# The attention stage of a two-layer cross-attention kernel: 56 of its 64 steps as a register loop instead of straight code

## The chip, the cores and the metric

The kernel runs on one core of a Trainium2 chip. The core has five engines with instruction streams of their own: TensorE (PE; its weight loads are listed as PEld), VectorE (DVE), ScalarE (ACT), GpSimd (POOL) and SyncE (SP), which here only issues transfers. They wait for one another through semaphores. The metric is the time of one execution on the device in microseconds, as the median of the runs.

## The reference

x has 8 batches of 112 tokens with 1024 features, the context 8 batches of 375 keys. All arithmetic is in fp32.

```python
x = x + xattn0(layernorm(x), ctx, Wq, bq, Wk, bk)      # one head, values are ctx itself
x = x + ffn0(layernorm(x), A, B, Wr)                   # LoRA of 4 experts, top 2, softmax gates
x = x + xattn1(layernorm(x), ctx, ctx, mask, wq, wk, wv, wo, 0)
x = x + ffn1(layernorm(x), route_w, A, Bw)             # LoRA of 8 experts, top 1

# xattn1: 32 query heads, 8 key/value heads, 128 features each, rotary positions
scores = einsum('bhqd,bhkd->bhqk', q, k) / sqrt(128)
attn = softmax(scores + mask)
out = einsum('bhqk,bhkd->bhqd', attn, v)
return out.reshape(bs, sq, 32 * 128) @ wo
```

The change concerns xattn1 from the scores on; its q, rotated k and v lie in DRAM by then.

## The kernel before

Stages follow one another, each in a block of its own: queries of layer 0, keys, layer 0, queries of layer 1, attention, and the final layer, which shares the attention stage's block. Between blocks all engines meet at a barrier. Every fp32 product is made from three products of a high and a low part (`split_product`, line 202), which is why most tiles have a `_high` that ScalarE makes by a rounding copy and a `_low` that GpSimd or VectorE makes by subtraction.

The attention stage has 64 steps `s`. Step `s` stands for batch `u = s % 8` and key/value head `g = s // 8`, with its four query heads. The engines run skewed. In step s TensorE (`step` under `block.tensor`) makes the first two score tiles of step s + 1, turns the normalised probabilities of step s (12 transposes, line 1564), makes the first output-projection tile y (`project`, 12 products), the other two score tiles of step s + 1, the second y tile, and the product of probabilities and values (9 products). VectorE adds the mask and takes row maxima (1343, 1347), makes e_p_t_low (1515), adds the two y tiles into an accumulator in SBUF (1505), inverts the row sums and multiplies four score rows by them (1360, 1363), and makes e_o_t_low (1527). ScalarE splits q, k and v, takes the exponentials (1354) and makes e_p_t_high and e_o_t_high. GpSimd makes the low parts of q, k (1319), v (1324) and wo (1481). SyncE issues the loads of q and k three steps ahead, of v two steps ahead and of wo in the first four steps of a head.

Order on an engine is that of the code; between engines it is set by semaphores that only count up. Each wait names a count worked out from s, for example `pe.wait_ge(normed, 4 * s + 4)` ahead of the transposes. Before the change s is a Python number at every step, so the count is a constant in the instruction. The function `known(s)` tells a number from a register; with a register the conditions that hold only for the first steps are taken as the general case. The other stages already have loops over registers (`eng.Fori`): line 547 and 551 in the queries of layer 0, 726 in the keys, 788 in layer 0, 1104 in the queries of layer 1.

Of the kernel before, what the change touches and what calls it, by code (L numbers as in the profile page):

```python
# [18 lines left out]
BATCH, SEQ, DIM = 8, 112, 1024  # L19
# [7 lines left out]
GROUPS, PER_GROUP = 8, 4  # L27
# [1211 lines left out]
def known(s):  # L1239

    return isinstance(s, int)
# [150 lines left out]
def attention_phase(nc, k, first):  # L1392

    with ExitStack() as ctx:
# [4 lines left out]
        STEPS = GROUPS * BATCH  # L1399
# [17 lines left out]

        def steps(eng, step):

            for s in range(STEPS):  # L1420
                step(s, s % BATCH, s // BATCH)

        @block.sync
        def _(sp):
            def load_wo(b, g, early):
                if not (early and b < 2):
                    sp.wait_ge(wo_low, 4 * g + b - 1)
                sp.dma_start(raw_wo[:, b % 2], k.wo1[g, :, :, b * 256:(b + 1) * 256]).then_inc(wo_in[b % 2], 16)

            def step(s, u, g):  # L1430
                last = known(s) and s >= STEPS - 4
                if not (last and s + 3 >= STEPS):
                    first.load_qk(sp, s + 3, (u + 3) % 8, g + (u + 3) // 8)
                if not (last and s + 2 >= STEPS):
                    first.load_v(sp, s + 2, (u + 2) % 8, g + (u + 2) // 8)
                if u < 4:
                    load_wo(u, g, s < 4)

            for q_stored in first.q_stored:
                sp.wait_ge(q_stored, 16 + 16 * HEADS // 2)  # L1440
            steps(sp, step)

        @block.scalar
        def _(act):
            def step(s, u, g):
                last = known(s) and s >= STEPS - 4
                more = not (last and s + 1 >= STEPS)
                if not (last and s + 2 >= STEPS):
                    first.qk_high_part(act, s + 2, (u + 2) % 8)
                for c in range(KEY_TILES):  # L1450
                    act.wait_ge(turned, 3 * s + c + 1)
                    if not (known(s) and s < 1):
                        act.wait_ge(o_acc, s)
                    act.activation(pt[0][:, c, :], p_bank[c][0:KEY_TILE, 0:HALF], ACT.Copy).then_inc(pt_high, 1)
                if more:
                    first.exps(act, s + 1, (u + 1) % 8, (0, 1))
                if more:
                    first.exps(act, s + 1, (u + 1) % 8, (2, 3))
                    first.v_high_part(act, s + 1, (u + 1) % 8)
                act.wait_ge(o_acc, s + 1)  # L1460
                act.activation(ot[0][:, (u // 4) % 2, :, (u % 4) * SEQ:(u % 4 + 1) * SEQ],
                               o_bank[:, 0:HALF].rearrange("p (h t) -> p h t", h=H), ACT.Copy).then_inc(o_high, 1)
                if u < 4:
                    act.wait_ge(wo_in[u % 2], 16 * (2 * g + u // 2) + 16)
                    if not (known(s) and s < 4):
                        act.wait_ge(y_acc, 2 * s - 6)
                    act.activation(wo[0][:, u], raw_wo[:, u % 2], ACT.Copy).then_inc(wo_high, 1)

            steps(act, step)

        @block.gpsimd
        def _(pool):
            def step(s, u, g):
                last = known(s) and s >= STEPS - 4
                if not (last and s + 2 >= STEPS):
                    first.qk_low_part(pool, s + 2, (u + 2) % 8)
                if not (last and s + 1 >= STEPS):
                    first.v_low_part(pool, s + 1, (u + 1) % 8)
                if u < 4:
                    pool.wait_ge(wo_high, 4 * g + u + 1)  # L1480
                    pool.tensor_tensor(wo[1][:, u], raw_wo[:, u % 2], f32(wo[0][:, u]),
                                       ALU.subtract).then_inc(wo_low, 1)
                if known(s) and s < 4:
                    pool.memset(k.yt[:, 2 * s:2 * s + 2, :], 0.0).then_inc(y_zeroed, 1)

            steps(pool, step)
# [313 lines left out]
```

## Time and profile before

| | us |
|---|---|
| median of 3 runs | 1940.21 |
| lowest and highest run | 1937.03, 1944.93 |
| the profiled execution's own time | 1937.03 |
| its span, first to last instruction | 1935.2 |
| TensorE busy | 1852.1 (96%) |
| VectorE busy | 1105.3 (57%) |
| ScalarE busy | 627.5 (32%) |
| GpSimd busy | 622.7 (32%) |

The profile is one execution. Busy time counts instructions that work on data; register operations, branches and semaphore operations are not counted as busy, though a line's own view lists them with their durations (PEldq and DVEq stand for the sequencers of TensorE and VectorE). Matmuls overlap, so their durations add up to more than the time between their starts. Times within the span are us from its start. The granted TensorE clock was 0.985 of full speed over the span and 1.00 in the steps looked at below.

### The profile page before, as it was taken

How to read it: one execution, taken by the hardware profiler on the slowest of the kernel's cores; microseconds unless marked ns; L12 is line 12 of the kernel's file. 1: busy time of each engine (PE TensorE's matmuls, PEld its weight loads, DVE VectorE, ACT ScalarE, POOL GpSimd, SP SyncE). 2: the span in 40 equal slices, each digit the busy share in tenths (PEclk: the TensorE clock that was granted, in tenths of full speed). 3: DMA queues.
4: the chain of work that ended last, by engine and by line, in shares of the span. 5: the costliest groups of instructions: out<-in, count | busy, mean ns of one | idle time of the engine just before them, and what ended most of it. 6: DMA issues, size and time to landing. Idle time of an engine off the chain costs nothing. (4 is left out here: it accounts for less than half of the span.)

```text
span 1935.2 us, 27961 instructions
## 1 busy us (share of the span) xinstructions
PE 1852.1 (96%) x9628; PEld 1666.0 (86%) x9628; DVE 1105.3 (57%) x2473; ACT 627.5 (32%) x1337; POOL 622.7 (32%) x427
## 2 busy tenths in 40 slices
PE   5999999999999999989999998799999999999996
PEld 5998999998677777768999997699999999999984
DVE  6631465554222222235666665877777777777766
ACT  2211211112222222221111112656666566665612
POOL 2323432225222222212222222634434344343413
PEclk9999999999999999999999999899999999999999
DMA  4112432345333333312222224333323233233403
GB/s 121 55 55 76 146 110 91 99 142 150 118 115 114 114 114 113 100 53 85 98 101 98 102 99 143 96 84 86 99 74 97 84 86 99 74 97 84 126 10 96
DMA packets 137965, 188.98 MB, mean 98 GB/s; under 512 B 41320, under 2 KB 107432, under 8 KB 137872
## 3 DMA queue, kind: packets, MB, share of 16 engines
q1 hardware_dynamic: 137872, 187.80, 31.6%
q8 instruction: 52, 0.85, 0.2%
q14 instruction: 41, 0.34, 0.1%
HBM read 141.14 MB, written 46.63 MB: 97 GB/s over the span
## 5 line engine op out<-in xcount | busy, mean ns | idle before, releaser
L202 PE MATMUL bank<-shared_operand_high,w_first_high 128*128 128x448 f32 (+1 forms) x768 | 279.5, 364 | 15.8 <-issue 4.8
L202 PE MATMUL bank<-shared_operand_high,w_first_low 128*128 128x448 f32 (+1 forms) x768 | 278.8, 363 | 0.0
L202 PE MATMUL bank<-shared_operand_low,w_first_high 128*128 128x448 f32 (+1 forms) x768 | 278.7, 363 | 0.0
L1354 ACT ACTIVATE e_scores<-e_scores,e_nmax 112x375 f32<-112x375 f32 x256 | 155.0, 610 | 126.1 <-DVE e_nmax L1347 120.9
L202 PE MATMUL bank<-e_o_t_high,e_wo_high 128*128 128x448 f32 x512 | 192.5, 376 | 1.3 <-DVE e_o_t_low L1527 1.3
L202 PE MATMUL bank<-e_o_t_high,e_wo_low 128*128 128x448 f32 x512 | 187.3, 366 | 0.0
L202 PE MATMUL bank<-e_o_t_low,e_wo_high 128*128 128x448 f32 x512 | 186.7, 365 | 0.0
L279 POOL TENSOR_TENSOR shared_operand_low<-ctx_raw,shared_operand_high 128x752 fp32r<-128x752 f32 x64 | 116.4, 1831 | 210.3 <-ACT shared_operand_high L275 210.3
L202 PEld LDWEIGHTS bank<-shared_operand_high,w_first_high 128*128 128x128 f32 x768 | 145.9, 190 | 27.9 <-issue 5.3
L202 PEld LDWEIGHTS bank<-shared_operand_low,w_first_high 128*128 128x128 f32 x768 | 145.9, 190 | 9.7
L202 PEld LDWEIGHTS bank<-shared_operand_high,w_first_low 128*128 128x128 f32 x768 | 145.7, 190 | 9.8
L1343 DVE CUSTOM_DVE_ANT_0 e_scores<-bank,e_mask 112x375 f32<-112x375 f32 x256 | 139.9, 546 | 12.1 <-PE bank L202 3.0
L1180 POOL TENSOR_TENSOR w_first_low<-aw_weights_then_ctx_rows,w_first_high 128x1024 fp32r<-128x1024 f32 x30 | 72.4, 2414 | 224.4 <-ACT w_first_high L1162 224.4
L1505 DVE TENSOR_TENSOR y_t<-bank,y_t 128x448 f32<-128x448 f32 x128 | 80.0, 625 | 107.3 <-PE bank L202 107.2
L1324 POOL TENSOR_TENSOR e_v_low<-e_raw_v,e_v_high 125x384 fp32r<-125x384 f32 x64 | 65.1, 1017 | 235.6 <-ACT e_v_high L1313 235.6
L202 PE MATMUL bank<-shared_operand_high,w_rest_low 128*128 128x376 f32 x384 | 128.5, 335 | 0.0
L202 PE MATMUL bank<-shared_operand_low,w_rest_high 128*128 128x376 f32 x384 | 128.4, 334 | 0.0
L202 PE MATMUL bank<-shared_operand_high,w_rest_high 128*128 128x376 f32 x384 | 127.9, 333 | 0.2 <-POOL w_rest_low L677 0.2
L275 ACT ACTIVATE shared_operand_high<-ctx_raw 128x752 fp32r<-128x752 f32 x64 | 52.2, 829 | 219.6 <-DMA ctx_raw<-in_ctx_t 201.1
L1162 ACT ACTIVATE w_first_high<-aw_weights_then_ctx_rows 128x1024 fp32r<-128x1024 f32 x30 | 31.8, 1061 | 261.3 <-PE bank L202 242.2
L202 PE MATMUL bank<-w_rest_high,shared_operand_high 128*125 128x512 f32 x288 | 114.2, 396 | 0.0
L202 PE MATMUL bank<-w_rest_low,shared_operand_high 128*125 128x512 f32 x288 | 113.7, 395 | 0.0
(173 smaller groups left out, 4214.8 us busy)
## 6 DMA issues: line engine op xcount, KB each, us to landing
ctx_raw<-in_ctx_t SPq DMA_DIRECT2D x64, 376.0 KB, 3.7
e_raw_wo<-in_wo SPq DMA_DIRECT2D x32, 512.0 KB, 5.5
aw_weights_then_ctx_rows<-in_wq SPq DMA_DIRECT2D x30, 512.0 KB, 3.6
q_rotated<-q_rotated_then_x_rows SPq DMA_DIRECT2D x64, 224.0 KB, 1.9
e_raw_q<-q_rotated SPq DMA_DIRECT2D x64, 224.0 KB, 2.8
k_rotated<-k_rotated_sb SPq DMA_DIRECT2D x64, 188.0 KB, 1.9
e_raw_k<-k_rotated SPq DMA_DIRECT2D x64, 188.0 KB, 2.9
aw_weights_then_ctx_rows<-in_ctx_nat SPq DMA_DIRECT2D x8, 1500.0 KB
```

Source lines behind the costliest of these rows:

```text
L202: mm = pe.matmul(out, stationary[a], moving[b], start=(first and i == 0), stop=(last and i == 2))
L275: act.activation(k.ctx_ring[0][slot][:, 2 * j:2 * j + 2, :], k.c_raw[:, j % 2], ACT.Copy).then_inc(done, 1)
L279: pool.tensor_tensor(k.ctx_ring[1][slot][:, 2 * j:2 * j + 2, :], k.c_raw[:, j % 2], f32(k.ctx_ring[0][slot][:, 2 * j:2 * j + 2, :]), ALU.s ...
L1162: act.activation(k.w_first[0][:, t], k.raw[:, t], ACT.Copy).then_inc(w_high, 1)
L1180: pool.tensor_tensor(k.w_first[1][:, t], k.raw[:, t], f32(k.w_first[0][:, t]), ALU.subtract).then_inc(w_low, 1)
L1324: pool.tensor_tensor(self.v[1][:, t], self.raw_v[:, t], f32(self.v[0][:, t]), ALU.subtract).then_inc(self.v_low, 1)
L1343: dve.tensor_tensor_reduce(self.s_buf[:, t, h, :], self.s_bank[h % 2][0:SEQ, 0:KEYS], self.mask[:, u, :], 1.0, LOWEST, ALU.add, ALU.max, s ...
L1354: act.activation(self.s_buf[:, t, h, :], self.s_buf[:, t, h, :], ACT.Exp, bias=self.nm[:, t, h:h + 1], accum_out=self.total[:, t, h:h + 1] ...
L1505: dve.tensor_tensor(k.yt[:, tile, at:at + HALF], y_bank[t][:, 0:HALF], k.yt[:, tile, at:at + HALF], ALU.add).then_inc(y_added, 1)
```

## The change

The helper that calls each engine's step changes. Before, it calls it 64 times with numbers. Now it calls it four times with numbers, then makes a loop over a register j from 0 to 6 whose body has the eight steps u = 4 to 11 with s = 8j + u, and then calls the last four steps with numbers. The loop is made on each of the five engines. The last four steps are written as before. A second line passes the same condition as before to the load of wo for the first four steps, in a form that a register allows. Nothing else changes; line numbers behind 1421 are 5 higher.

```diff
         def steps(eng, step):
 
-            for s in range(STEPS):
-                step(s, s % BATCH, s // BATCH)
+            for s in range(4):
+                step(s, s, 0)
+            with eng.Fori(0, GROUPS - 1) as j:
+                for u in range(4, 12):
+                    step(8 * j + u, u % 8, j + u // 8)
+            for s in range(STEPS - 4, STEPS):
+                step(s, s % 8, GROUPS - 1)
...
                 if u < 4:
-                    load_wo(u, g, s < 4)
+                    load_wo(u, g, known(s))
```

In the listings, REGISTER_ALU and ISA without operands are register operations. First TensorE, at the transposes of one step and the start of its first y tile (bank6). Before:

```order
L1564 MATMUL bank2<-ident,e_scores 125x112 [waits e_pt_low,e_normed]
L1564 MATMUL bank2<-ident,e_scores 125x112 x3
L1564 MATMUL bank3<-ident,e_scores 125x112 [waits e_pt_low]
L1564 MATMUL bank3<-ident,e_scores 125x112 x3
L1564 MATMUL bank4<-ident,e_scores 125x112 [waits e_pt_low]
L1564 MATMUL bank4<-ident,e_scores 125x112 x3
L202 MATMUL bank6<-e_o_t_high,e_wo_high 128x448 [waits e_y_added,e_wo_low,e_o_low]
```

The same place in the loop's body:

```order
L1564 REGISTER_ALU
L1567 ISA [waits e_normed]
L1569 MATMUL bank2<-ident,e_scores 125x112 [waits e_pt_low]
L1569 MATMUL bank2<-ident,e_scores 125x112 x3
L1567 REGISTER_ALU
L1569 MATMUL bank3<-ident,e_scores 125x112 [waits e_pt_low]
L1569 MATMUL bank3<-ident,e_scores 125x112 x3
L1569 MATMUL bank4<-ident,e_scores 125x112 [waits e_pt_low]
L1569 MATMUL bank4<-ident,e_scores 125x112 x3
L1550 REGISTER_ALU [waits e_o_low]
L1551 REGISTER_ALU [waits e_wo_low]
L202 MATMUL bank6<-e_o_t_high,e_wo_high 128x448 [waits e_y_added]
```

The matrix instructions are the same; the wait for the normalised rows (e_normed) now stands on a register operation ahead of them.

Then VectorE, from the last masked score tile of a step (bank1) over the second y addition (bank7) to e_o_t_low. Before:

```order
L1343 ISA e_scores,e_max<-bank1,e_mask 112x375 [waits e_scored,e_turned]
L1343 ISA e_max 112x1
L1347 TENSOR_SCALAR e_nmax<-e_max 112x1 [waits e_masked]
L1505 TENSOR_TENSOR y_t<-bank7,y_t 128x448 [waits e_y_added,e_y_zeroed,e_y_acc]
L1360 RECIPROCAL e_inv<-e_total 112x4 [waits e_exped]
L1363 TENSOR_SCALAR e_scores<-e_scores,e_inv 112x375 [waits e_inverted]
L1363 TENSOR_SCALAR e_scores<-e_scores,e_inv 112x375 x3
L1527 TENSOR_TENSOR e_o_t_low<-bank5,e_o_t_high 128x4x112 [waits e_o_high]
```

In the loop's body:

```order
L1339 REGISTER_ALU
L1343 ISA e_scores,e_max<-bank1,e_mask 112x375 [waits e_scored,e_turned]
L1343 ISA e_max 112x1
L1347 TENSOR_SCALAR e_nmax<-e_max 112x1 [waits e_masked]
L1509 REGISTER_ALU [waits e_y_zeroed,e_y_acc]
L1510 TENSOR_TENSOR y_t<-bank7,y_t 128x448 [waits e_y_added]
L1360 RECIPROCAL e_inv<-e_total 112x4 [waits e_exped]
L1361 REGISTER_ALU
L1363 TENSOR_SCALAR e_scores<-e_scores,e_inv 112x375 [waits e_inverted]
L1363 TENSOR_SCALAR e_scores<-e_scores,e_inv 112x375 x3
L1532 TENSOR_TENSOR e_o_t_low<-bank5,e_o_t_high 128x4x112 [waits e_o_high]
```

The wait for TensorE's y tile (e_y_acc) has moved to a register operation, and one more stands ahead of the masked tile and one behind the reciprocal. The loop's whole body on VectorE has 283 rows in the listing (each repeated row counted), of which 12 a step are register operations; the body of the key stage's loop (line 694) has 119.

## Rows read from the trace of the kernel before

**Rows 1.** The page, busy us, share of the span, instructions.

```profile
PE 1852.1 (96%) x9628; PEld 1666.0 (86%) x9628; DVE 1105.3 (57%) x2473; ACT 627.5 (32%) x1337; POOL 622.7 (32%) x427
```

**Rows 2.** Chain of waits, attention stage: start us, us, what.

```profile
1257.36 1.30 PE bank L1564 x12
1258.66 8.80 PE bank L202 x45
...
1831.80 1.30 PE bank L1564 x12
```

**Rows 3.** Stretch table: PE, PEld, DVE, ACT, POOL busy us (count), clock, DMA.

```profile
1257.00:1267.00 10.00, 10.00 (x59) 9.45 (x58) 7.70 (x23) 5.74 (x16) 3.12 (x3) 1.00 0.21 60
```

**Rows 4.** Timeline, VectorE: start us, us, line, op, out<-in, idle before.

```profile
1301.49 0.62 DVE L1505 TENSOR_TENSOR y_t<-bank,y_t 128x448 f32<-128x448 f32 x1 [0.30 <-PE bank L202]
...
1304.94 0.62 DVE L1505 TENSOR_TENSOR y_t<-bank,y_t 128x448 f32<-128x448 f32 x1 [1.24 <-PE bank L202]
...
1305.69 1.45 DVE L1363 TENSOR_SCALAR e_scores<-e_scores,e_inv 112x375 f32<-112x375 f32 x4
```

**Rows 5.** Timeline, the same step on the other engines.

```profile
1303.74 0.61 ACT L1354 ACTIVATE e_scores<-e_scores,e_nmax 112x375 f32<-112x375 f32 x1
...
1304.54 0.36 PE L202 MATMUL bank<-e_o_t_high,e_wo_low 128*128 128x448 f32 x1
...
1304.94 1.02 POOL L1324 TENSOR_TENSOR e_v_low<-e_raw_v,e_v_high 125x384 fp32r<-125x384 f32 x1 [2.21 <-ACT e_v_high L1313]
...
1307.43 0.18 PEld L1564 LDWEIGHTS bank<-ident,e_scores 112*125 112x125 f32 x1
```

**Rows 6.** Timeline, the step in which the normalisations end late, and its neighbours.

```profile
1748.66 1.02 POOL L1324 TENSOR_TENSOR e_v_low<-e_raw_v,e_v_high 125x384 fp32r<-125x384 f32 x1 [5.42 <-ACT e_v_high L1313]
...
1749.06 1.81 DVE L1363 TENSOR_SCALAR e_scores<-e_scores,e_inv 112x375 f32<-112x375 f32 x4
...
1750.92 0.18 PEld L1564 LDWEIGHTS bank<-ident,e_scores 112*125 112x125 f32 x1
...
1740.88 0.59 PE L1564 MATMUL bank<-ident,e_scores 112*125 112x112 f32 x4
...
1750.97 0.42 PE L1564 MATMUL bank<-ident,e_scores 112*125 112x112 f32 x2
...
1761.08 0.37 PE L1564 MATMUL bank<-ident,e_scores 112*125 112x112 f32 x2
```

**Rows 7.** Timeline, waits on register operations in loops at 487 and 1004 us.

```profile
487.11 0.43 ACT L893 ACTIVATE c_exp_t<-bank 125x336 f32<-125x336 f32 x1
...
487.67 0.45 PEld L1053 LDWEIGHTS bank<-aw_weights_then_ctx_rows,c_exp_t 125*112 125x112 f32 x2 [5.39 <-issue]
...
1003.67 0.37 PE L202 MATMUL bank<-shared_operand_high,w_first_low 128*128 128x448 f32 x1
...
1004.16 0.62 DVE L736 TENSOR_TENSOR q_straight<-bank,q_rope 128x448 f32<-128x448 f32 x1 [0.93 <-PE bank L202]
```

**Rows 8.** Line 1104's branches (ns min/median/max), and products around one.

```profile
L1104 PEldq COMPARE_BRANCH  x14: 76/208/211, 917.7 to 1170.6; - x14
...
L1104 DVEq COMPARE_BRANCH  x14: 50/56/63, 923.5 to 1176.4; - x14
...
1014.82 0.37 PE L202 MATMUL bank<-shared_operand_high,w_first_high 128*128 128x448 f32 x1
1015.02 0.36 PE L202 MATMUL bank<-shared_operand_low,w_first_high 128*128 128x448 f32 x1
```

**Rows 9.** Transfer queues, 572 to 783 us, then 1241 to 1833: packets, MB, share.

```profile
q8 instruction: 1, 0.02, 0.0%
...
q8 instruction: 27, 0.44, 0.3%
```

**Rows 10.** The page's transfer issues: count, KB each, median us to landing.

```profile
e_raw_wo<-in_wo SPq DMA_DIRECT2D x32, 512.0 KB, 5.5
...
k_rotated<-k_rotated_sb SPq DMA_DIRECT2D x64, 188.0 KB, 1.9
```

## The prediction

> **What bounds the kernel now.** I read the busy shares first. TensorE is busy for 96% of the span [rows 1]. The change touches only the attention stage, 64 steps from about 1202 to 1850 us, so the chain of waits over that stage came next. There each step shows twelve transposes (1.30 us) and 45 products (8.80 us), and no other engine; from the transposes at 1257.36 to those at 1831.80 lie 57 steps, so one takes 574.44 / 57 = 10.08 us [rows 2]. The table by stretches gives VectorE 7.70 us of such a step and GpSimd 3.12 [rows 3]. TensorE alone sets the pace, so a change of control flow costs only where it makes TensorE late.
>
> Then I looked for what is nearly late. In the step from 1297 to 1307 the last product of the second y tile starts at 1304.54 and lasts 0.36, to 1304.90 [rows 5]; VectorE's second y addition starts at 1304.94, and the four row normalisations run from 1305.69 for 1.45 us, to 1307.14 [rows 4]. TensorE loads the first normalised rows as weights at 1307.43 [rows 5]. That leaves 0.29 us. VectorE's other work has more room: it stands idle 0.30 us before the first y addition and 1.24 us before the second [rows 4].
>
> The four normalisations have a second condition. GpSimd's e_v_low starts at 1304.94 and ends at 1305.96, inside the first of them [rows 5]. In one step of the 59 it starts at 1748.66, only 0.40 us ahead of the normalisations at 1749.06 instead of 0.75, and they then take 1.81 us instead of 1.45 [rows 6]. So their end follows the end of e_v_low. That follows the last exponential (ScalarE, 1303.74), which waits for VectorE's last row maximum.
>
> The same late step shows what lateness costs. The normalisations end at 1750.87, the weight load starts at 1750.92, and the transposes start at 1740.88, 1750.97 and 1761.08 [rows 6]: 10.09 and 10.11 us apart, 20.20 for two steps where 2 x 10.08 = 20.16 is the mean. A delay of 0.36 us cost about 0.05.
>
> **The change, part by part.** It removes nothing that works on data: every product, vector operation and transfer stays, in its order. Steps 4 to 59 (56 of them) become seven passes of a loop with eight steps in its body, so there are six jumps back on each of the five engines. It adds register operations that work out what to wait for, and moves some waits onto them.
>
> *TensorE's wait for the normalised rows.* It sat on a weight load, and now sits on a register operation ahead of the transposes. On the weight load the reaction is 0.05 us (1750.87 to 1750.92) [rows 6]. In the register form, in a loop of the layer-0 stage, ScalarE's c_exp_t ends at 487.11 + 0.43 = 487.54 and the weight load follows at 487.67 [rows 7]: 0.13. I take 0.13.
>
> *VectorE's waits.* In the attention stage the y addition follows its product by 0.04 us (1304.90 to 1304.94) [rows 4, 5]. In the loop of the query stage, where the wait sits on a register operation, the product ends at 1003.67 + 0.37 = 1004.04 and the vector operation starts at 1004.16 [rows 7]: 0.12. One exposed register operation on VectorE is thus worth 0.08. Twelve are added per step. Those behind an operation of half a microsecond are hidden by it; three stand behind a short e_nmax and one ahead of each y addition. On the way to the last row maximum one is exposed, since the first score of that pair waits for TensorE anyway. So the last exponential, e_v_low and the end of the normalisations come 0.08 later: 1307.22. The one ahead of the second y addition shifts the start of the normalisations by 0.08 also, beside the same e_v_low, and doesn't add.
>
> *Together.* 1307.22 + 0.13 = 1307.35, before the 1307.43 at which TensorE is free for the load. Spare: 0.08 us. Cost for 56 steps: 0. It can't be below nothing, as in steady steps TensorE waits for nothing that could go. Above, the bound is both y additions, the score pair and TensorE's own form exposed in full, 4 x 0.08 + 0.13 - 0.29 = 0.16 us per step, 56 x 0.16 = 9 us. I take 0, since the late step lost next to nothing with 0.36 us of delay.
>
> *TensorE's jump back.* The branch takes 208 ns in its sequencer, but the products around one (1014.82, 1015.02) start 0.20 us apart, as everywhere in that stage [rows 8]: the queue covers it. Cost 0. If the queue were empty at that point, 6 x about 0.4 = 2.4 us.
>
> *VectorE's jump back.* 56 ns [rows 8] and a few register operations, perhaps 0.4 us (estimate: five at 0.08). It stands behind e_o_t_low (about 0.6 us) and ahead of the idle 0.30. Cost 0 to 0.1 per pass; I take 0.05, 0.3 in all. ScalarE, GpSimd and the queue that issues the loads have more idle time: the stage's loads go out well ahead, at least 10 us, and the largest of them lands in 5.5 us [rows 10].
>
> *Control flow by the skill.* The Trainium skill ("Advanced Engine Details and Errata", Control Flow Timing) puts a compare-and-branch at about 108 ns. By that the six would be 0.6 us if exposed; the trace has 208 on TensorE and 56 on VectorE, and I go by the trace.
>
> **Sum.** The profiled execution took 1937.03 us (span 1935.2 and 1.8 around it). Plus 0 for the steps and 0.3 for the passes is 1937.3. The median of the runs is 1940.21, 3.2 above the profiled one, so the forecast on the median's scale is 1940.5, rounded to 1941.
>
> **Rivals.**
>
> *A. The instructions must be fetched again at each jump back.* Straight code is fetched as it goes: between 1241 and 1833 us the trace has 27 instruction packets on q8 alone [rows 9]. Against this rival: in the second and third passes of the layer-0 loop (572 to 783 us) q8 has a single packet [rows 9], and it belongs to the code behind the loop, so those bodies stayed at hand. For it: the new bodies are larger. TensorE's has 8 x 57 product pairs, 912 instructions without register operations; the key stage's loop has 768. VectorE's has 283 rows in the listing against 119 in the key stage. If VectorE's body no longer stays, it stops for one fetch per jump. The transfers nearest in size land 1.9 us after issue, the largest of the stage after 5.5 [rows 10]. Of these 0.30 is idle time at the y addition and about 0.2 spare further down: 1.4 to 5.0 us lost per jump, 8 to 30 for six, the short transfer being nearer in size. Time: 1949 to 1970; I take 1.7 us per jump, 10 in all, 1951. It begins to cost once the stop exceeds 0.5 us; the kernel is slower by over 0.5% once it exceeds 0.5 + 9.7 / 6 = 2.1.
>
> The Trainium skill ("Runtime: NRT & Kernel Launch", Instruction fetch mechanics) speaks for this rival: a taken branch whose target lies outside the pages held makes the engine wait until that page has been fetched. The packets above fit such paging, but no jump of this trace shows a stop.
>
> *B. The spare 0.08 us isn't there.* One more exposed register operation on the path of the last exponential is enough. At 0.1 us lost per step it gives 56 x 0.1 = 5.6: 1946. For it: 0.08 is the size of one such operation. Against: the late step, where the transposes hardly moved.
>
> *C. The loop helps.* Fetches of straight code could disturb work; one step of 59 came 0.36 us late. But the packets of q8 take 0.3% of the transfer engines' time [rows 9], and that step cost 0.05 us. All such savings together stay under 1 us: 1940. A gain of 0.5% has no wait from which it could come.
>
> **How the numbers follow.** Within 0.5% (9.7 us) a measurement of this kernel can't be told from no change. Chances: forecast 0.64, own range 1937 to 1946; A 0.18; B 0.13; C or something unseen 0.05. Slower by over 0.5%: 0.12 of A, 0.02 of B, 0.01 of the rest, 0.15. Faster: 0.03. Same: 0.82. The range 1936 to 1951 leaves out the upper half of A and small tails.
>
> **What would show it.** In the profile after: steps of 10.08 us from 1257 on, without idle time of TensorE ahead of the transposes (L1569); normalisations that end 0.05 to 0.12 us closer to the load, starting beside an e_v_low that ends later by the same; a gap of at most 0.4 us on VectorE every eighth step. A is right if instruction packets recur in every pass and VectorE or TensorE stops for over 0.5 us every 80 us. B is right if the load of L1569 has "idle before" in nearly every step. I am wrong altogether if a wait other than that for the normalised rows ends last on TensorE, or if the two runs differ outside 1240 to 1810 us.

## The result and the profile after

The changed kernel takes 1973.2 us (median of four runs, 1967.67 to 1980.11), the kernel before 1942.6 (four runs). The ratio is 1.0154, 95% interval 1.0131 to 1.0179: 1.5% or about 31 us slower. Forecast was 1941, range 1936 to 1951. The prediction was wrong.

The page of the changed kernel answers [rows 1]: busy us, share, instructions; the granted clock of TensorE in 40 slices; the two queues that bring instructions (packets, MB, share).

```profile
PE 1869.6 (95%) x9628; PEld 1676.1 (85%) x9628; DVE 1116.1 (57%) x2473; ACT 630.0 (32%) x1337; POOL 623.7 (32%) x427
...
PEclk9999999998999999989999998999999999999998
...
q8 instruction: 29, 0.48, 0.1%
q14 instruction: 52, 0.43, 0.1%
```

TensorE has the same 9628 products but is busy 17 us longer: in places it now runs at a lower clock. q8 brings 29 packets, where the kernel before took 27 in the attention stage alone [rows 9].

The chain of waits, which in [rows 2] was nothing but TensorE, is broken about every 87 us (start us, us, what):

```profile
1316.38 1.30 PE bank L1569 x12
1317.68 7.78 PE bank L202 x39
...
1326.22 4.36 issue
...
1341.17 2.34 PE bank L1569 x12
1343.51 8.61 PE bank L202 x39
```

"Issue" is time in which an engine waits for nothing that the profile shows. VectorE's timeline says which one (start us, us, engine, line, operation, out<-in, idle before it and why):

```profile
1326.06 0.63 DVE L1532 TENSOR_TENSOR e_o_t_low<-bank,e_o_t_high 128x448 fp32r<-128x448 f32 x1
1330.96 0.55 DVE L1343 CUSTOM_DVE_ANT_0 e_scores<-bank,e_mask 112x375 f32<-112x375 f32 x1 [4.28 <-issue]
...
1337.29 3.75 DVE L1363 TENSOR_SCALAR e_scores<-e_scores,e_inv 112x375 f32<-112x375 f32 x4
```

e_o_t_low at 1326.06 is the last vector operation of the loop body, the row maximum at 1330.96 the first. Between them lies the jump back. Line 1422 in the stretch from 1325 to 1332 us (operation, count, ns min/median/max, first and last start):

```profile
L1422 DVEq COMPARE_BRANCH  x1: 68/68/68, 1326.1 to 1326.1; - x1
...
L1422 DVEq FUSED_REGOPS  x1: 98/98/98, 1330.6 to 1330.6; - x1
```

The branch itself takes 68 ns, but the next register operation starts 4.4 us later. At the six jumps back the first row maximum has 4.28, 3.72, 3.64, 3.77, 3.96 and 3.59 us of such idle time before it. The seventh time, when the branch falls through, there is none. ScalarE, GpSimd and SyncE go on 0.25 to 0.30 us behind their jumps, TensorE without a gap in its products.

What a stop costs is read from the transposes, once in each step:

```profile
1326.32 1.46 PE L1569 MATMUL bank<-ident,e_scores 112*125 112x112 f32 x12
1341.17 2.34 PE L1569 MATMUL bank<-ident,e_scores 112*125 112x112 f32 x12 [2.67 <-DVE e_scores L1363]
1352.97 1.46 PE L1569 MATMUL bank<-ident,e_scores 112*125 112x112 f32 x12
1363.04 1.46 PE L1569 MATMUL bank<-ident,e_scores 112*125 112x112 f32 x12
```

Starts 14.85, 11.80 and 10.07 us apart: two steps are 6.5 us longer than 2 x 10.08. For the other five jumps the same two steps are 7.2, 5.8, 4.4, 7.4 and 5.8 us longer, together 37 us; the spans differ by 1970.4 - 1935.2 = 35.2. All other steps from the sixth on have the period of before, 10.06 and 10.09 in turn. So the whole loss lies at the six jumps.

A stop of 4 us costs 6 us, so something adds to it. The normalisations at 1337.29 take 3.75 us instead of 1.45 [rows 4]. Beside them on GpSimd:

```profile
1337.54 1.04 POOL L1324 TENSOR_TENSOR e_v_low<-e_raw_v,e_v_high 125x384 fp32r<-125x384 f32 x1 [6.06 <-ACT e_v_high L1313]
1338.60 1.18 POOL L1319 TENSOR_TENSOR e_q_low<-e_raw_q,e_q_high 128x448 fp32r<-128x448 f32 x1
1339.74 1.08 POOL L1319 TENSOR_TENSOR e_k_low<-e_raw_k,e_k_high 128x376 fp32r<-128x376 f32 x1
```

The normalisations end at 1341.04, 0.22 us behind e_k_low (1340.82). In a steady step only the tail of e_v_low lay beside the first of them [rows 5]. Last, the table by stretches (busy us of PE, PEld, DVE, ACT, POOL, then granted clock, share and GB/s of the transfers):

```profile
1341.00:1342.00 1.00, 0.83 (x6) 0.84 (x7) 1.00 (x4) 0.11 (x1) 0.00 (x0) 0.88 0.27 82
1342.00:1345.00 3.00, 3.00 (x13) 2.83 (x12) 2.54 (x9) 2.43 (x6) 0.00 (x0) 0.50 0.54 143
```

After TensorE has been idle for 2.67 us, its granted clock is 0.50 (1.2 instead of 2.4 GHz), from shortly before 1342 to shortly after 1345, and the twelve transposes take 2.34 us instead of 1.46. This part of the loss varies. TensorE idles 2.61 to 2.67 us at every one of the six jumps, and the second of the two steps is longer by 1.7, 2.9, 1.7, 0.1, 2.9 and 1.7 us: at five jumps the clock falls, at the fourth, after 2.64 us of idle time, it stays at 1.00.

### The profile page after: what moved, and what is told of

It reads as the page before. It is cut to its first block and busy times, and to the rows that moved or that the text cites. A ratio compares the mean times of both kernels' runs of the same rounds, so it can differ in the third digit from the quotient of the medians.

```text
span 1970.4 us, 30192 instructions
## 1 busy us (share of the span) xinstructions
PE 1869.6 (95%) x9628; PEld 1676.1 (85%) x9628; DVE 1116.1 (57%) x2473; ACT 630.0 (32%) x1337; POOL 623.7 (32%) x427
## 5 line engine op out<-in xcount | busy, mean ns | idle before, releaser
L1569 PE MATMUL bank<-ident,e_scores 112*125 112x112 f32 x768 | 104.1, 290 | 28.7 <-DVE e_scores L1363 28.7
L1569 PEld LDWEIGHTS bank<-ident,e_scores 112*125 112x125 f32 x768 | 100.8, 204 | 32.3 <-issue 18.8
L1363 DVE TENSOR_SCALAR e_scores<-e_scores,e_inv 112x375 f32<-112x375 f32 x256 | 118.1, 521 | 2.2
```

Source lines behind the costliest of these rows:

```text
L1363: dve.tensor_scalar(self.s_buf[:, t, h, :], self.s_buf[:, t, h, :], self.inv[:, t, h:h + 1], None, ALU.mult).then_inc(self.normed, 1)
L1569: mm = pe.transpose(p_bank[c][0:KEY_TILE, h * SEQ:(h + 1) * SEQ], s_buf[:, t, h, c * KEY_TILE:(c + 1) * KEY_TILE], k.ident[0:SEQ, 0:SEQ])
```

## The experiments

Edits are shown in part; "..." marks lines left out. Each kernel shares its runs of the kernel before with those sent at the same time: 1938.9 us for the first four, 1938.6 for pause to no_memset, 1940.4 for shifted and act_long_13. "Instructions" of a loop body are rows of the trace in one pass.

**1. Whose loop is it?** dve_straight: in the changed kernel, VectorE alone is straight again.

```
+        def straight(eng, step):
+            for s in range(STEPS):
+                step(s, s % BATCH, s // BATCH)
...
-            steps(dve, step)
+            straight(dve, step)
```

> The changed kernel, but VectorE's 64 steps are straight code again; the other four engines keep the register loop. Theory (each jump back of VectorE's loop stops its sequencer for some 4 us, since its body of 330 instructions is fetched anew, and the step behind adds what TensorE then idles and runs at the lower clock): no step longer than 10.3 us between steps 5 and 59, 1938 to 1946 us, ratio to before 0.998 to 1.003. Rival (register loops or waits against registers cost it in general, or TensorE's own jump back of 0.21 us does): most of the 31 us stays, 1960 to 1973 us.

Measured: 1940.3 us, ratio 1.000 (0.998 to 1.002). Steps 5 to 59 take 10.06 to 10.17 us. The loops of the other four engines cost nothing that can be measured.

dve_alone is the mirror: the same edit on the four others, VectorE stays in the loop.

> The mirror of the former: only VectorE runs the 56 steps as the loop of 7 passes, the other four engines as straight code. Theory: the same six stops of 3.7 to 4.4 us on VectorE, 1968 to 1976 us, and instruction packets that recur once or more in every pass; the packets of TensorE's straight code make no difference. Rival (the loss needs TensorE's or ScalarE's loop): 1940 to 1950 us.

Measured: 1976.0 us, ratio 1.0175 (1.013 to 1.022), with a stop at each of the six jumps. The first of them, in its timeline:

```profile
1335.01 0.63 DVE L1536 TENSOR_TENSOR e_o_t_low<-bank,e_o_t_high 128x448 fp32r<-128x448 f32 x1
1339.04 0.55 DVE L1343 CUSTOM_DVE_ANT_0 e_scores<-bank,e_mask 112x375 f32<-112x375 f32 x1 [3.40 <-issue]
```

Undoing the part and doing the part alone agree: the loss is VectorE's jump back. A price of the loops, or of the register waits, on the other four engines is ruled out.

**2. The jump, or the length of its body?** dve_small gives VectorE 14 passes of 4 steps, 178 instructions instead of 330.

```
+            with dve.Fori(1, 2 * GROUPS - 1) as i:
+                for n in range(4):
+                    step(4 * i + n, None, 0, n, i)
```

> All five engines in loops, but VectorE's has a body of 4 steps in 14 passes instead of 8 steps in 7 (the half of y_t and of e_o_t is chosen by a register; for every second pass it takes the mask of another batch, a part of the result left wrong). Its body is half as long, some 170 instructions, and jumps back 13 times. Theory (length of the body is the cause): no stop above 0.5 us at any of the 13 jumps, 1939 to 1947 us, the few register operations more included. Rival (a jump back in this place costs 4 us whatever the body's length): 13 stops, 13 times some 5.9 us more than before, about 2017 us; a rival between (the fetched pages matter, not the length): some of the 13 stop.

Measured: 1938.5 us, ratio 0.999 (0.997 to 1.001). It jumps back 13 times, and the next operation follows in 0.3 us each time. Line 1549 is its loop, over the whole run:

```profile
L1549 DVEq FUSED_REGOPS  x14: 85/85/98, 1251.0 to 1776.5; - x14
...
L1549 DVEq COMPARE_BRANCH  x14: 50/56/68, 1292.4 to 1816.6; - x14
```

Over 1330 to 1812 us q14 brings no packet at all. So a jump back in this place is free when the body is short, and so are VectorE's register waits. act_long asks the same of another engine: VectorE straight, and ScalarE's body of 233 instructions (no stop) made longer.

```
+                if not known(s):
+                    for _ in range(14):
+                        act.sem_inc(k.passed, 1)
```

> VectorE straight, the other four in the loop as changed, and ScalarE's loop body lengthened by 14 semaphore increments in each step, put where it idles for 1.4 us between the second and third exponential: 345 instructions instead of 233. Theory (length of the body): ScalarE, whose jump back cost 0.25 us with 233, now stops 3.7 to 4.4 us at each of six jumps; its copy of the turned scores is due some 2.3 us behind the jump, so about 2 us or more of each reaches TensorE: 1953 to 1972 us. Rival (the stop is particular to VectorE or to its place in memory): no stop, 1939 to 1947 us.

Measured: 1970.5 us, ratio 1.016 (1.012 to 1.020). ScalarE now stops behind each jump; e_wo_high at 1327.85 was queued ahead of the jump and covers 1.0 us of it:

```profile
1327.85 1.05 ACT L1479 ACTIVATE e_wo_high<-e_raw_wo 128x1024 fp32r<-128x1024 f32 x1
1331.89 0.58 ACT L1304 ACTIVATE e_q_high<-e_raw_q 128x448 fp32r<-128x448 f32 x1 [3.00 <-issue]
```

The stop is 4.07 us (branch at 1327.58, next register operation at 1331.65), and 3.65 to 4.14 at the other five jumps. It is nothing particular to VectorE.

**3. Where is the limit?** VectorE's instruction packets (on q14, 8 KiB each) come 128 rows apart. I took it that in both stopping kernels one came 4 or 5 rows ahead of the body's end, and that the body must not touch a fourth block of 128 instructions. Two kernels were meant to test this. shifted puts 84 increments ahead of VectorE's stage, which moves the same 330 instructions against the blocks:

```
             dve.sem_inc(y_added, 2)
+            for _ in range(84):
+                dve.sem_inc(k.passed, 1)
```

> The changed kernel with 84 semaphore increments put into VectorE's stream ahead of the attention stage: the loop and its 330 instructions are the same, but lie 84 instructions further on. In the changed kernel VectorE's instruction packets come at rows 128 apart, and one comes 4 rows ahead of the loop's end, so the body touches a fourth block of 128 by 4 instructions; shifted by 84 it lies in three. Theory P (blocks: a body in three blocks of 128 is held, one in four is not): no stop over 0.5 us at the jumps, 1938 to 1950 us with what the increments cost at the head. Theory L (length alone, somewhere between 233 and 330 instructions): six stops of about 4 us as before, 1970 to 1981 us.

Measured: 1985.0 us, ratio 1.024 (1.019 to 1.028), six stops of 3.6 to 4.2 us, and about 10 us for the increments at the head. act_long_13 has 13 increments for each step instead of 14:

> As act_long (VectorE straight, ScalarE's body lengthened), but with 13 increments in each step instead of 14: 337 instructions instead of 345. In act_long a packet came 5 rows ahead of the end of ScalarE's body; with 8 fewer the body ends before that boundary. Theory P (blocks): no stop of ScalarE, 1937 to 1945 us, 27 us less for 8 instructions less. Theory L (length): stops of about 4 us as in act_long, 1966 to 1972 us.

Measured: 1968.6 us, ratio 1.016 (1.012 to 1.020), six stops again. That looks as if the block theory fell in both, but neither kernel tests it, because I had misread the packets.

Inside a body a packet starts shortly after the engine has entered a new block. In the changed kernel the last packet of a pass starts behind row 284 of VectorE's 330, 46 rows ahead of the end; shifted moves it to row 201 and brings another behind row 325, still inside the body. On ScalarE the last one starts behind row 297 of 345 in act_long and behind rows 306 to 325 of 337 in act_long_13. So all four bodies reach into a fourth block.

Five kernels with fewer increments looked for the length instead; each has one time only, beside 1943.1 (the first two) and 1940.7 us for the kernel before:

> As act_long, with 2 increments in each step: ScalarE's body has 249 instructions (it had 233 without a stop, and 337 and 345 with one). Theory (256 instructions are held, two blocks of 128 as the packets bring them): no stop, span near 1936 to 1942 us. Rival (the limit lies elsewhere between 233 and 330): stops of 4 us and 1963 to 1970 us here would put it below 249.

> As act_long, with 4 increments in each step: 265 instructions. Theory (256 held): six stops of some 4 us on ScalarE, 1963 to 1971 us. Rival (the limit lies higher, at most at 330): no stop, 1936 to 1942 us.

> As act_long, with 6 increments in each step: 281 instructions in ScalarE's body; 265 went without a stop, 337 with one. Theory A (the limit is at 256 and some instructions ahead of the last boundary are still at hand, so that it shows within 30 of it): six stops of some 4 us, 1963 to 1971 us. Rival B (the limit is near 320): no stop, 1932 to 1942 us.

> 297 instructions in ScalarE's body. Theory A: six stops, 1963 to 1971 us. Rival B (limit near 320): no stop, 1932 to 1942 us.

> 313 instructions in ScalarE's body. Theory A: six stops, 1963 to 1971 us. Rival B (limit near 320): no stop here either, 1932 to 1942 us.

Measured: 249 instructions 1936.8 us, 265 1932.6, 281 1938.2, 297 1934.9, 313 1975.1. The first two rows are of act_long_8 behind its jump back, the last two of act_long_10:

```profile
1326.58 1.05 ACT L1479 ACTIVATE e_wo_high<-e_raw_wo 128x1024 fp32r<-128x1024 f32 x1
1327.52 0.57 ACT L1304 ACTIVATE e_q_high<-e_raw_q 128x448 fp32r<-128x448 f32 x1
```

```profile
1332.44 1.05 ACT L1479 ACTIVATE e_wo_high<-e_raw_wo 128x1024 fp32r<-128x1024 f32 x1
1336.37 0.58 ACT L1304 ACTIVATE e_q_high<-e_raw_q 128x448 fp32r<-128x448 f32 x1 [2.88 <-issue]
```

The limit is sharp: 16 instructions more bring all six stops and some 35 us (1975.1 against 1940.7 of the kernel before). It lies between 297 and 313 on ScalarE, neither at 256 as I had thought nor near 320. The packets change at the same place. In the pass from 1406.9 to 1487.5 us of act_long_8 and in the pass from 1417.85 to 1503.92 of act_long_10 they are

```profile
q14 instruction: 2, 0.02, 0.1%
```

```profile
q14 instruction: 7, 0.06, 0.2%
```

The two are those of VectorE's straight code, as in dve_straight; so ScalarE fetches nothing in a pass of 297 instructions, and five packets in one of 313.

The last of the five starts behind rows 300 to 302, and in act_long behind 297: a block ends near row 297, where the body of act_long_8 ends too. Every body here that stops on ScalarE or VectorE reaches into a fourth block, and the ScalarE body of 297 does not. What sets the limit thus stays open between two rules that give the same answer in all these runs: the length alone, or the blocks that the body touches. The five packets for a body in four blocks speak for the second, since one block more is fetched than the body lies in. A body of about 320 instructions that starts at the head of a block would tell the two apart.

**4. One price for each jump?** body16: three passes of 16 steps, on all engines.

```
-            with eng.Fori(0, GROUPS - 1) as j:
-                for u in range(4, 12):
-                    step(8 * j + u, u % 8, j + u // 8)
-            for s in range(STEPS - 4, STEPS):
-                step(s, s % 8, GROUPS - 1)
+            with eng.Fori(0, 3) as j:
+                for u in range(4, 20):
+                    step(16 * j + u, u % 8, 2 * j + u // 8)
+            for s in range(STEPS - 12, STEPS):
+                step(s, s % 8, s // 8)
```

> The changed kernel with loop bodies of 16 steps in 3 passes and the last 12 steps straight: two jumps back instead of six, bodies of some 660 instructions on VectorE, 466 on ScalarE and 2040 on TensorE. Theory (a price for each jump, whatever lies beyond the length that is held): VectorE and ScalarE stop about 4 us at both jumps, largely at the same time, 6 to 9 us for each, 1951 to 1959 us; if TensorE's body is now too long as well, up to 8 us more. Rival (the loss goes with the bytes fetched in the loop, not with the jumps): about 1970 us.

Measured: 1948.1 us, ratio 1.0052 (1.003 to 1.007): 9.5 us, or 4.8 for each of two jumps, where six jumps cost 30.6, 5.1 each. In the traces the steps around a jump lose 6.1 us each here and 6.2 in the changed kernel. The price goes with the number of jumps. TensorE's body has 2042 instructions here, and its branch now stops too (ns; the smallest of the three is the branch that falls through, the other two jump):

```profile
L1422 PEldq COMPARE_BRANCH  x3: 79/3497/3989, 1409.3 to 1743.9; - x3
```

In the changed kernel, with 1022 instructions, that branch took 0.21. Yet the weight loads that TensorE had queued go on until 1412.6, and the next one is late by only a quarter of the stop:

```profile
1413.53 0.17 PEld L202 LDWEIGHTS bank<-e_k_high,e_q_high 128*112 128x112 f32 x1 [0.95 <-issue]
```

At the second jump 0.44 us of 3.50 show.

**5. What turns 4 us into 6?** pause is straight code with 50 semaphore increments on VectorE where the loop would jump. It waits for nothing and fetches nothing anew.

```
+                if s in (12, 20, 28, 36, 44, 52):
+                    for _ in range(50):
+                        dve.sem_inc(k.passed, 1)
```

> The kernel before (straight code on all engines) with 50 semaphore increments put into VectorE's stream at the head of steps 12, 20, 28, 36, 44 and 52, where the changed kernel's jumps back stop it: a pause of about 3.5 to 4.5 us at each, without any jump or fetch. Theory (the stop of VectorE is the whole cause, and what follows it, normalisations that now meet GpSimd's work and a lower TensorE clock, comes from any such stop): 5 to 7 us for each, 1967 to 1980 us, and four normalisations of over 3 us in the step behind each. Rival (fetching beside it does a part of the harm): 1955 to 1964 us, near 4 us or less for each.

Measured: 1969.5 us, ratio 1.0176 (1.012 to 1.023): 31 us, as the loop. The first pause is 4.58 us of idle time (4.22 to 4.58 at the six), and the normalisations behind it are slow as well:

```profile
1335.61 0.55 DVE L1343 CUSTOM_DVE_ANT_0 e_scores<-bank,e_mask 112x375 f32<-112x375 f32 x1 [4.58 <-issue]
...
1341.67 3.03 DVE L1363 TENSOR_SCALAR e_scores<-e_scores,e_inv 112x375 f32<-112x375 f32 x4
```

So a stop of this size makes a loss of this size without jump or fetch. That the medians are equal is in part luck. In the traces the six pauses cost 28.6 us and the six jumps 37, though a pause is 4.40 us of idle time in the mean and a stop of the loop 3.83. Of the 8.5 us between them, 5.6 lie in the second step, where TensorE's clock fell at three pauses and at five jumps. In the first step the jumps lose 2.9 us more, with stops that are shorter by 6 x 0.57 = 3.4 us in all, so 6.3 us need a reason. The normalisations take 3.75 us in the loop and 3.03 here, and they start 6.32 us after the first row maximum there and 6.07 here: 6 x 0.97 = 5.8. By this estimate about half a microsecond of all six is left for the fetching itself.

short_lows keeps the stops but shortens GpSimd's work in the loop (its result lacks most of the low parts):

```
-            pool.tensor_tensor(low[:, t], raw[:, t], f32(high[:, t]), ALU.subtract).then_inc(self.qk_low, 1)
...
+                few = (slice(None), t, slice(0, 1), slice(0, 8)) if n == 0 else (slice(None), t, slice(0, 8))
+                pool.tensor_tensor(low[few], raw[few], f32(high[few]), ALU.subtract).then_inc(self.qk_low, 1)
...
```

> The changed kernel, but in the loop GpSimd's subtractions for the low parts of q, k and v write only 8 columns each (the rest of the low parts keeps old values: the result is left wrong), so that they last some 0.1 to 0.3 us instead of 1.0 to 1.2. Theory (about a third of the loss is that behind a stop the normalisations run into these subtractions): the stops of 3.7 to 4.4 us stay, the normalisations behind them take about 1.5 us instead of 3.7, each jump costs 3 to 4.5 us instead of 5.9, 1957 to 1966 us. Rival (the normalisations are slow for another reason, or it costs nothing further on): 1970 to 1976 us.

Measured: 1944.3 us, ratio 1.0035 (1.0005 to 1.006), further down than I expected. At the first jump (the third row is of the table by stretches):

```profile
1328.96 1.46 PE L1574 MATMUL bank<-ident,e_scores 112*125 112x112 f32 x12
1340.06 1.56 PE L1574 MATMUL bank<-ident,e_scores 112*125 112x112 f32 x12 [0.29 <-DVE e_scores L1368]
...
1342.00:1345.00 3.00, 3.00 (x18) 2.80 (x17) 2.38 (x5) 1.37 (x5) 0.00 (x0) 1.00 0.53 145
```

The step takes 11.10 us, 1.0 over the usual, TensorE idles 0.29 us and its clock stays at 1.00. The stop is shorter too: 3.03 us from branch to next operation, against 4.42. Comparing this jump with the first of the changed kernel splits the 6.5 us lost there; it is an estimate from two traces. 1.4 for the longer stop; 2.3 since the normalisations take 3.75 instead of about 1.4; 1.7 since TensorE, idle for so long, runs the next step's head at half its clock (11.80 against 10.08); the rest, 1.1, is what a stop of 3 us costs by itself, so VectorE's slack hides some 1.9 us. 1.4 + 2.3 + 1.7 + 1.1 = 6.5. Why the stops are shorter in short_lows (3.0 to 3.5 us) stays open.

**6. A version that beats both.** The rule seen here, that a normalisation is held by GpSimd's running instruction, also slows the head of the stage in the kernel before: steps 1 to 3 take 13.1, 12.4 and 8.9 us. no_memset drops GpSimd's four memsets of y_t; the first addition into each half tile becomes a copy.

```
-                if known(s) and s < 4:
-                    pool.memset(k.yt[:, 2 * s:2 * s + 2, :], 0.0).then_inc(y_zeroed, 1)
...
+                if known(s) and s < 12:
+                    dve.tensor_copy(k.yt[:, tile, at:at + HALF], y_bank[t][:, 0:HALF]).then_inc(y_added, 1)
+                    return
```

> The kernel before without GpSimd's four memsets of y_t in steps 0 to 3: the first addition into each half tile (steps 4 to 11) is a copy instead. In the kernel before steps 1 to 3 last 13.1, 12.4 and 8.9 us, and normalisations in them up to 5.2 us, since they wait until GpSimd's running memset or subtraction is over. Theory (a normalisation is held by GpSimd's running instruction): steps 1 to 3 shorten by 2 to 4 us each, 1928 to 1936 us. Rival (these steps wait for the load of e_raw_wo or for e_wo_low, which stay): 1938 to 1942 us.

Measured: 1934.1 us, ratio 0.998 (0.995 to 1.0003), not told apart from no change. In the profile steps 1 to 4 take 42.4 us instead of 44.6, which fits the theory but is no more than a hint. late_wo_low adds one wait to it:

```
+                if known(s) and s < 4:
+                    pool.wait_ge(normed, 4 * s + 8)
                 if u < 4:
                     pool.wait_ge(wo_high, 4 * g + u + 1)
```

> The kernel before without the memsets of y_t, as no_memset, and in steps 0 to 3 GpSimd also waits for VectorE's normalisations of the next step before it starts e_wo_low. In no_memset each of steps 1 to 4 still takes 10.2 to 11.8 us, and the normalisations 4.24 us, since e_v_low (1.0 us) and e_wo_low (2.4 us) run across them. Theory (a normalisation waits for GpSimd's running instruction): the normalisations take some 2.1 us, steps 1 to 4 some 8 to 8.7 us, in all 6 to 8 us less than no_memset: 1925 to 1931 us. Rival (GpSimd's chain of 5.6 us a step, now serial with the normalisations, sets the pace): 1930 to 1938 us.

Measured: 1929.9 us against 1943.1 for the kernel before in the same comparison, ratio 0.9928 (0.990 to 0.995). It beats both. Its transposes, steps 1 to 4:

```profile
1219.51 2.35 PE L1566 MATMUL bank<-ident,e_scores 112*125 112x112 f32 x12 [1.90 <-DVE e_scores L1363]
1227.84 1.56 PE L1566 MATMUL bank<-ident,e_scores 112*125 112x112 f32 x12 [1.28 <-DVE e_scores L1363]
1235.95 1.76 PE L1566 MATMUL bank<-ident,e_scores 112*125 112x112 f32 x12 [2.30 <-DVE e_scores L1363]
1244.08 1.56 PE L1566 MATMUL bank<-ident,e_scores 112*125 112x112 f32 x12 [1.11 <-DVE e_scores L1363]
```

They lie 8.1 to 8.3 us apart, and steps 1 to 4 take 34.7 us together, 9.8 less than in the kernel before. The normalisations now end before e_wo_low starts (start us, us):

```profile
1217.33 2.13 DVE L1363 TENSOR_SCALAR e_scores<-e_scores,e_inv 112x375 f32<-112x375 f32 x4
...
1219.54 2.36 POOL L1483 TENSOR_TENSOR e_wo_low<-e_raw_wo,e_wo_high 128x1024 fp32r<-128x1024 f32 x1 [0.94 <-DVE e_scores L1363]
```

## Why the prediction was wrong, by its own steps

*What bounds the kernel:* held. TensorE's pace of 10.08 us is the same in every step that no jump disturbs.

*TensorE's and VectorE's waits in register form, 0 for 56 steps:* held. dve_straight, with all of TensorE's waits in that form, shows no change, and dve_small, with VectorE's as well, neither. In a steady step of the changed kernel the normalisations end at 1304.34 + 1.46 = 1305.80 and the weight load follows at 1306.00:

```profile
1304.34 1.46 DVE L1363 TENSOR_SCALAR e_scores<-e_scores,e_inv 112x375 f32<-112x375 f32 x4
...
1306.00 1.45 PEld L1569 LDWEIGHTS bank<-ident,e_scores 112*125 112x125 f32 x12
```

That is 0.20 us, where it was 0.29 [rows 4, 5]: 0.09 closer, forecast 0.05 to 0.12. Rival B is out.

*TensorE's jump back, 0:* held for this body, and for the reason given, that the queue covers it: the branch took 0.21 us and the products show no gap. body16 shows how far that goes, since there even a branch of 4 us was mostly covered.

*VectorE's jump back, 0.05 us a pass, 0.3 in all:* this is the step that failed. It measured a stop of 3.8 to 4.4 us from the branch to the next register operation, and a loss of 4.4 to 7.4 us a jump. I priced the branch and its register operations, as the short loops of [rows 8] show them, and these are still right (63 ns). They are the price of a jump whose target is at hand. Nor did the term hold any of what follows a stop, the held normalisations and the lower clock.

*Rival A* named the cause, and its signs came: stops of over 0.5 us on VectorE about every 87 us, instruction packets in every pass: between 1326.2 and 1413.4 us, from one jump to the next, the transfer queues of the changed kernel show

```profile
q14 instruction: 5, 0.04, 0.1%
```

and dve_straight between 1417 and 1497 us, where VectorE's straight code has to be fetched anyway, 2. Rival A's chance of 0.18 and its size were both too small. The chance, since my evidence against it, one q8 packet in two passes [rows 9], came from another engine (q8 brings TensorE's code: 52 packets in the run of the kernel before, 29 here): TensorE's body had grown from 768 products and weight loads to 912, VectorE's from 119 listed rows to 283, beyond anything that the trace had shown to stay. For VectorE nothing spoke against it. The size, since I took the nearest short transfer, 1.9 us to landing [rows 10], for a stop that measured 3.8 to 4.4, midway between it and the 5.5 of the largest; and since I let every further microsecond count once. Rival A had 1.4 to 5.0 us lost per jump and took 1.7; 5.1 was lost by the medians and about 6 in the traces.

That second part was in my rows and I read it for small delays alone. I saw the end of the normalisations follow e_v_low, and that 0.36 us of delay cost 0.05 [rows 6]. After a stop of 4 us VectorE and GpSimd catch up side by side: then all of e_v_low, e_q_low and e_k_low fall on the normalisations. A slack measured with a small delay doesn't price a large one.

*Rival C* (the loop helps): no run shows a gain from fewer instructions fetched.

The Trainium skill ("Runtime: NRT & Kernel Launch", Instruction fetch mechanics) says that a taken branch to a target outside the pages held stalls for a fetch, and the runs agree in kind. It puts what is held at 512 instructions for most engines and 2048 for TensorE, in blocks of 16 KiB. Here q14's packets are of 8 KiB, and ScalarE stops with a body of 313, VectorE of 330 and TensorE of 2042, so the body of a loop has less room than that. This need not contradict the figure: if four blocks of 128 are held and one of them is the block ahead, three are left for the body. The five packets of a pass fit this, and no run tests it.

## What to carry to other kernels

Count the instructions of a loop body on each engine by itself, register operations and increments included, and compare with the longest body on that engine which the trace shows repeating without a stop. On ScalarE 297 went free and 313 did not, on VectorE 178 did and 330 did not, and past the limit each jump back stopped the sequencer for about 4 us. Halve the body, or keep that engine alone in straight code, as dve_small and dve_straight did at no cost. And price a stop on an engine with slack by what it will collide with when it resumes, not by stop minus slack.

## What the runs showed of the hardware

- The stop of a jump back whose target isn't at hand, from the branch to the next register operation: 3.6 to 4.4 us on VectorE (3.0 to 3.5 in short_lows), 3.6 to 4.3 on ScalarE, 3.5 and 4.0 on TensorE. The first two show as "idle, issue" behind a branch of 45 to 68 ns; on TensorE the branch row itself is long. In the first stop of the changed kernel, 4.42 us, the first packet of q14 starts 2.4 us after the branch and takes 0.37, and the next operation follows 1.6 us later.
- Its threshold is sharp. On ScalarE: 297 instructions 1934.9 us, 313 instructions 1975.1 us (one time each; the kernel before beside them took 1940.7).
- TensorE's queue covered 3.0 of 3.99 and 3.1 of 3.50 us of its own stops; ScalarE's queued operation covered 1.0.
- A normalisation (VectorE tensor by scalar, 112x375 f32, 0.40 us) is held by the GpSimd instruction that runs beside it: the 26 of the changed kernel that took over 0.55 us all end 0.21 to 0.22 us after such an instruction.
- After 2.61 to 2.67 us of idle time TensorE's granted clock fell to 0.50 at five of six jumps, and the step behind lost 1.7 or 2.9 us; once, after 2.64 us, it stayed at 1.00, as it did after 0.29 us in short_lows.
